# Moving half of the tap expansions from attention into the MLP

**Profiler page.** How to read it: one execution, slowest core, us unless ns; L and a number is a source line. 1 busy time by engine, 2 the same in 40 slices (tenths; PEclk the granted TensorE clock), 3 DMA queues, 4 the chain that set the end, 5 groups by cost and what they waited for, 6 DMA issues and landing times. The chain is left out here.

```text
span 3450.4 us, 86941 instructions
## 1 busy us (share of the span) xinstructions
PE 3299.2 (96%) x31288; PEld 3199.6 (93%) x31288; DVE 2625.2 (76%) x6465; ACT 2016.5 (58%) x5410; POOL 1149.2 (33%) x2151
## 2 busy tenths in 40 slices
PE   7999999999799999999978869999999899999999
PEld 6999998899799999999978869989999899989999
DVE  6777777777467676767679989979999788875554
ACT  5777777777344444444436656668999655532222
POOL 4333333333244444444323300014444356630000
PEclk9999999999899999999989989999999999999999
DMA  2677888711012111212178866645555788877775
GB/s 67 183 237 237 259 283 271 254 56 46 22 50 55 48 53 48 56 44 56 48 201 258 265 186 186 199 130 161 169 166 165 211 235 234 236 223 231 226 223 175
DMA packets 473215, 556.40 MB, mean 161 GB/s; under 512 B 78805, under 2 KB 332122, under 8 KB 472794
## 3 DMA queue, kind: packets, MB, share of 16 engines
q1 hardware_dynamic: 447450, 531.57, 51.7%
q10 hardware_dynamic: 25344, 19.27, 1.7%
HBM read 405.31 MB, written 258.67 MB: 192 GB/s over the span
## 5 line engine op out<-in xcount | busy, mean ns | idle before, releaser
L1468 PE MATMUL PS<-dw_grid,dw_mats 128*128 128x196 f32 (+1 forms) x3840 | 627.3, 327 | 34.2 <-DVE dw_mats L1400 34.2
L1468 PEld LDWEIGHTS PS<-dw_grid,dw_mats 128*128 128x128 f32 x3840 | 626.5, 192 | 34.6 <-issue 34.6
L1283 PE MATMUL PS<-mlp_w,mlp_hid 128*128 128x192 f32 x2352 | 414.4, 326 | 0.5 <-ACT mlp_hid L820 0.5
L1396 DVE COPY dw_grid<-X 32x392 f32<-32x392 f32 (+1 forms) x480 | 290.0, 604 | 163.8 <-PE PS L1468 149.6
L1283 PEld LDWEIGHTS PS<-mlp_w,mlp_hid 128*128 128x128 f32 x2352 | 378.6, 190 | 0.8 <-ACT mlp_hid L820 0.8
L1823 PE MATMUL PS<-grn_gain,down_hi 128*128 128x384 f32 x1176 | 353.2, 362 | 10.3 <-POOL X_low L1776 10.3
L820 ACT ACTIVATE mlp_hid<-PS,mlp_b 128x256 f32<-128x256 f32 x588 | 247.5, 472 | 112.1 <-PE PS L811 112.1
L546 ACT ACTIVATE att_vbd<-PS,att_rs 64x96 f32<-64x96 f32 x784 | 264.7, 338 | 12.7 <-DVE att_rows L476 5.4
L1776 POOL TENSOR_TENSOR X_low<-X,down_hi 128x128 fp32r<-128x128 f32 x196 | 208.9, 1066 | 152.5 <-ACT down_hi L1786 152.5
L1134 POOL COPY X<-mlp_x 128x192 f32<-128x192 f32 x196 | 114.7, 585 | 432.5 <-DVE mlp_x L1210 432.0
L1435 ACT ACTIVATE dw_res<-PS,dw_brow 128x196 f32<-128x196 f32 x192 | 81.8, 426 | 298.2 <-PE PS L1468 298.2
(11 more groups left out here) (254 smaller groups left out, 9805.2 us busy)
## 6 DMA issues: line engine op xcount, KB each, us to landing
scratch_hid<-hid_hid SPq DMA_DIRECT2D x196, 320.0 KB, 3.4
down_hid<-scratch_hid SPq DMA_DIRECT2D x196, 320.0 KB, 3.6
scratch_wide<-scratch_taps SPq DMA_DIRECT2D x64, 960.0 KB, 6.1
dw_raw<-scratch_wide SPq DMA_DIRECT2D x96, 640.0 KB, 4.3
scratch_wide<-scratch_taps SPq DMA_DIRECT2D x64, 768.0 KB, 5.5
dw_raw<-scratch_wide SPq DMA_DIRECT2D x96, 512.0 KB, 3.6
scratch_u<-mlp_u SPq DMA_DIRECT2D x56, 378.0 KB, 3.0
att_x<-in_x SPq DMA_DIRECT2D x196, 96.0 KB, 2.3
```

The source lines that it names most:

```text
L1283: last = nc.tensor.matmul(psD[i], hid[:, p.buf(2), m, i * 128:(i + 1) * 128], w2[:, m, :], start=(m == 0), stop=(m == MC - 1))
L1396: last = nc.vector.tensor_copy(dst, src)
L1468: last = nc.tensor.matmul(dst[:, :, ys, :], m, src, start=(i == 0), stop=(i == len(steps) - 1))
```

**Old kernel.**

- time, median of 3 (lowest to highest): 3455.33 us (3449.75 to 3456.88)
- the profiled execution's own time: 3452.14 us
- its span: 3450.4 us
- mean granted TensorE clock: 0.982
- TensorE matmul busy: 3299.2 us (96%)
- VectorE busy: 2625.2 us (76%)
- ScalarE busy: 2016.5 us (58%)
- hardware DMA queue q1: 531.57 MB, 51.7% of 16 engines
- instruction queues q8 and q14: 421 packets, 5.55 MB

**Computes.**

```python
# block 0 (window attention and MLP)
a = o @ proj_w + proj_b + xw
m = _layernorm(a, ln2_g, ln2_b)
m = gelu(m @ fc1_w + fc1_b) @ fc2_w + fc2_b + a
# block 1: Sobel
edges = concatenate([depthwise3x3(x, sobel_x), depthwise3x3(x, sobel_y)], axis=1)
x = x + gelu(layernorm(einsum('bchw,oc->bohw', edges, fusion_w) + fusion_b))
# block 2: a 7x7 depthwise convolution, then an MLP with a global norm
y = conv_general_dilated(x, dw_w, padding=((3, 3), (3, 3)), feature_group_count=DIM) + dw_b
...
# block 3: w_lk is 13x13, w_b0..w_b5 are 5x5 to 3x3, dilated
out = bn_eval(dwconv(x, w_lk, 1), ...)
for i, (w, r) in enumerate(zip(branch_ws, dilates)):
    out = out + bn_eval(dwconv(x, w, r), ...)
```

**Change tried.** Attention issues an expansion behind every second block from 28 on, and only the 64 of the 7x7 kernel. The 64 of the 13x13 kernel are issued in the MLP, behind the store of the smoothed rows of each of the first 50 of 56 pieces: one behind most, two behind every third or fourth (64 over 50). The convolution stages wait for all 128 as before.

```diff
@@ attention, block.sync
-                if 0 <= j - HEAD < EXPANSIONS:
-                    expand(sp, d, j - HEAD, expanded)
+                if 0 <= j - HEAD < EXPANSIONS and (j - HEAD) % 2 == 0:
+                    expand(sp, d, (j - HEAD) // 2, expanded)
@@
-def mlp_and_sobel(nc, a, d, X, PS, base):
+def mlp_and_sobel(nc, a, d, X, PS, base, expanded):
@@ mlp_and_sobel, block.sync
                     sp.wait_ge(q["smoothed"], done + 1)
                     sp.wait_ge(q["v_stored"], done * 16 + 16)
                     sp.dma_start(d["v"][img, k * CH:(k + 1) * CH, first + 1:first + 9, :], strip[:, n_strip % 2, k, :, 1:HW + 1]).then_inc(q["v_stored"], 16)
+                    half = EXPANSIONS // 2
+                    for e in range(min(done * half // 50, half), min((done + 1) * half // 50, half)):
+                        expand(sp, d, half + e, expanded)
                     if done == (NS - 1) * KC:
@@ build
-            mlp_and_sobel(nc, a, d, X, PS, base)
+            mlp_and_sobel(nc, a, d, X, PS, base, expanded)
```

**Effect.** New time over old: 0.9974, so close to no change.

| | before | changed |
|---|---|---|
| time, median (lowest to highest) of 13 runs each | 3454.75 us (3448.24 to 3460.05) | 3446.29 us (3440.28 to 3449.68) |
| ratio to before, 95% interval | | 0.9974 [0.9965, 0.9983] |
| span of the profiled execution | 3450.4 us | 3444.5 us |

The ratio is 9.0 us less (3454.75 x 0.0026), between 5.9 and 12.1 by its interval; the two medians differ by 8.5. The same work is done: 556.40 MB in 473,215 DMA packets, as before. These are lines of the page after: the DMA share in 40 slices of 86 us, the queues, and the medians from issue to landing.

What follows compares the result with a forecast made beforehand. The prediction took TensorE to set the pace in attention and to be busy throughout the MLP. Gaining 9.4 us in attention and paying 1.5 in the MLP gave net 8: 3455.3 - 8 = 3447 us, range 3440 to 3456.

Steps and rivals of the forecast that it cites:

- The cause: Attention beside the 13x13 expansions: TensorE sets the pace, with 2.8 us idle at the score matmuls that only issue explains.
- Beside the 13x13 half, 8.6 us to be given back: Attention: 64 blocks beside 13x13 expansions each pay 0.134 us; moving these out gives back 8.6 us.
- The 7x7 half thinned, 0.8 us: Attention: 7x7 expansions spread over twice the blocks at half rate; about 1.5 of their 2.3 us cost stays.
- The MLP, 1.5 us of cost: MLP: taking 64 expansions, about 225 us of transfers, raises the DMA share from 0.19 to about 0.49; 1.5 us put down.
- The way to slower: stores of u behind expansions: MLP: u store lands at 9.1 us, past 7.6; 1.5 us in 28 strips, 42 us, about 3490 us; slower 0.07.
- The sum: Whole kernel: 9.4 us gained in attention, 1.5 us put down for the MLP, net 8 us, giving 3447 us.

**Why the prediction was right.**

The forecast was 3447 us, 8 us less; 3446.29 was measured, with a ratio of 0.9974 [0.9965, 0.9983] to before, which is 9.0 us less. By its steps:

- **The cause.** The main cause is that transfers of 960 KB behind every attention block made TensorE's own instructions arrive late. It shows in the profile as idle time of TensorE that ends on "issue", nearly always (22 of the 23 stops of over 0.2 us seen between 128 and 870 us) inside a group of matmuls where the program has no wait: 5.3 us in nine stops in one trace of the kernel before, 3.4 us in six in another, none in the changed kernel. Every stop ends 1.22 to 1.59 us after a 16 KB packet of the instruction queue has landed, and the stops lie whole numbers of 256-instruction packets of TensorE's code apart. Shorter delays at the ends of such packets make up the rest: they and the stops hold 7.5 of the 7.6 us and all of the 5.2 us that the matmuls beside the 13x13 half took more than in the changed kernel. With the 13x13 half alone moved into the MLP the kernel was 7.3 us faster than before (0.9979 [0.9969, 0.9990]) and had no such stop. With that half back behind every attention block, at another place, and the 7x7 half in the MLP, it was only 2.8 us faster (0.9992 [0.9983, 1.0001], which leaves room for nothing at all), with seven stops beside those transfers. The prediction had named the idle time and that only issue explained it, but not what it was.
- **Beside the 13x13 half, 8.6 us to be given back.** The 64 blocks beside it took 281.6 us in the first trace of the kernel before, 279.5 in a second, and 274.0 in the changed kernel: 7.6 and 5.5 us. The term was 1.0 to 3.1 us too large. Most of the first 1.0 us comes from the pace it was held against, 4.269 us a block with no expansions about: the changed kernel's blocks there took 4.281. The other 2.1 us come from reading one execution, and one with more stops than the next.
- **The 7x7 half thinned, 0.8 us.** The prediction kept 1.5 of 2.3 us as cost, a gain of 0.8. The 64 blocks beside it went from 275.4 and 275.1 us to 273.8: 1.3 to 1.6 us, of which 0.9 us (274.7 to 273.8) is what the thinning adds when the other half has been moved already. No expansions at all beside attention gave 273.0 in that stretch. Half of the rate did little harm even with 960 KB transfers: with those behind every second block 128 blocks took 549.8 us, against 547.8 in the changed kernel, 546.9 with no expansions beside attention, and 557.0 and 554.6 in the two traces of the kernel before.
- **The MLP, 1.5 us of cost.** It cost nothing that shows: from first to last matmul of the second layer it took 814.5 us with a DMA share of 0.19 in the 740 us looked at, of 0.44 with the 13x13 half, and of 0.64 with both. The share had been put at 0.49 for the 0.44: the 225 us of transfers were taken at all engines busy, where the 280 GB/s behind that figure go with 0.85, which makes it 0.45. The 1.5 us had no reason of its own. TensorE needs a new packet of instructions every 16.5 us there against 7.1 in attention, and each had landed 12 to 18 us before it was used, so one that is late by a few microseconds finds TensorE still supplied.
- **The way to slower: stores of u behind expansions.** The mechanism is real and was too small. The median landing of such a store rose from 3.0 to 5.9 us, below the 7.6 us at which it would have touched the next piece, and VectorE waited 0.9 us as before. With all 128 expansions in the MLP the median was 7.5 us and VectorE waited 6.1 us in five waits, and TensorE was still busy in all of 740 us.
- **The sum.** Its terms were 8.6 + 0.8 - 1.5, or about 8. In the traces they are 5.5 to 7.6, 1.3 to 1.6, and 0: 6.8 to 9.2 us, beside the 5.9 to 12.1 us of the timed interval. Two misses offset each other, the first term too large and the third where nothing was lost; that the sum came within about 1 us is in part luck. The sum also leaves out that the first 22 blocks took 5.0 to 6.1 us more in the changed kernel's one trace, with which attention as a whole was only 1.8 to 3.0 us shorter. The timed executions, 5.9 to 12.1 us shorter, speak against such a loss in most of them.

Behind this stands, from the Trainium skill, "DMA: Bandwidth & Descriptors", section "Queues, rings and completion order", that each DMA engine takes turns between the queues that have work, one whole packet at a time. By that rule an instruction transfer waits its turn behind packets of the data queue, which would make it late where those engines are busy. The traces agree so far: of the 23 stops seen in four traces of three kernels, 20 lie in stretches with a DMA share of about 0.85, two at 0.75, one at 0.53, and none after 128 us in attention at 0.47 or below nor in the MLP at 0.64. How long an instruction packet stood in line isn't in the records, which begin when it starts; but from TensorE's passing a packet's end to the start of the next packet it took 1.8 us with no expansions about and 4.2 and 4.3 beside the dense 960 KB transfers (medians). That turns between the queues are what makes up those 2.3 us and more is not shown.

What stays open: the first 22 blocks of attention took 95.7 to 96.7 us in three traces and 98.8 to 101.8 in four. The three are those of the kernels with dense 960 KB transfers in attention, so chance and kernel cannot be told apart by the traces alone; but the kernel with only the 13x13 half moved, with the same queue entries up to there as the kernel before, is among the four. The difference arises in three blocks (13.7 to 14.1 us in the three, 16.8 to 19.9 in the four), where ScalarE waited 2.0 to 2.5 us in the three and 4.9 to 6.3 in the four for something that the profile doesn't show, and TensorE's granted clock fell to half there, for 3.4 to 6.8 us, in the four alone. Its cause is not known.

**What to carry to other kernels.**

When the busiest engine idles on "issue" inside a group of instructions with no semaphore wait, look at the instruction queue: 960 KB transfers at a DMA share of 0.85 cost TensorE 5.5 to 7.6 us in some 280 here, and the same bytes cost nothing at 0.44 to 0.64 beside a stage that uses up its instructions at under half the rate. Put bulk copies that nobody waits for soon beside the stage that has few and long instructions. To tell such stops from others, count the engine's instructions from one to the next: here they stood whole numbers of 256 apart. And where a term of a forecast is made of a few rare stops, one trace gives it only to 2 or 3 us.

**What the runs showed of the hardware.**

- The code of TensorE came in packets of 16,384 bytes during the execution (257 packets, 4.21 MB on q8), one for about 120 matmuls with their weight loads. At a block every 4.27 us that is one in 7.1 us.
- TensorE had at most one such packet in hand beyond the one it was running. The next started 1.8 us (median) after it had passed the end of one with no expansions about, 4.2 us beside dense 960 KB transfers.
- After a late packet had landed TensorE took another 1.22 to 1.59 us to go on (3.7 and 4.0 us in two stops before the first expansion), and no packet in seven traces was used less than 1.2 us after its landing.
- The places where it can stop for want of code are fixed in the code: of its instructions every 256th. Matmuls 2489, 6797, 8115, 9551 and 10269 were stops in more than one execution.
